# The second pass: a 128-row root spread, and scaled tokens in a second PSUM bank

### What does this kernel compute?

```python
# layer 0 (metaformer), x is (128, 128, 56, 56)
x = x + _L0_conv_ref(_ln_c(x), L0_conv_W)
t = _to_tokens(x)                      # (B, 3136 tokens, 128 channels)
t = t + _L0_ffn_ref(_ln_t(t), W, V, gamma, beta)
x = _from_tokens(t, x)

def _L0_ffn_ref(x, W, V, gamma, beta):
    Wx = einsum('bti,hi->bth', x, W)   # then batch norm over all B*T tokens
    def step(yt, wx_t):
        yt = sigmoid(wx_t + yt @ V.T)
        return (yt, yt)
    _, ys = scan(step, y0, swapaxes(Wx, 0, 1))
```

### Which lines change?

The root spread contracts over 128 rows instead of 2: its weights are -1/32 in rows 0 and 1 and zero in the others, and the other 126 rows of the two root buffers are filled with zeros by a DMA each. The scaled tokens (`xr`) move from SBUF to PSUM banks 2 and 3, one per chain; the multiply writes them there in step order, and the cast and the low part read them there. The roots keep banks 0 and 1 alone, so a spread waits for the multiply of the block before instead of that of two blocks before.

```diff
@@ -144,7 +144,7 @@
             return ctx.enter_context(nc.semaphore(name))
 
 
-        ARENA = 47060
+        ARENA = 46132
         arena = sb("arena", [128, ARENA])
         taken = [0]
 
@@ -195,7 +195,6 @@
         assert taken[0] <= XS1 + 2 * TOK
         chunk[1] = group_tokens()
 
-        xr = carve(CHAINS * BT * COLS).rearrange("p (h n) -> p h n", h=CHAINS)
         xr_h = carve(CHAINS * BT * COLS).bitcast(F16).rearrange("p (k h n) -> p k h n", k=2, h=CHAINS)
         xr_l = carve(CHAINS * BT * COLS).bitcast(F16).rearrange("p (k h n) -> p k h n", k=2, h=CHAINS)
         ys = carve(2 * BT * CHAINS * COLS).rearrange("p (k t h c) -> p k t h c", k=2, t=BT, h=CHAINS)
@@ -238,7 +237,8 @@
         pick_own = sb("pick_own", [128, 2 * TPI, 128], F16)
         sel_pair = sb("sel_pair", [128, 70])
         sel_one = sb("sel_one", [128, 63])
-        ones2 = sb("ones2", [2, 128], F16)
+        ones2 = sb("ones2", [128, 128], F16)
+        blank = sb("blank", [128, TN], F16)
         gam = sb("gam", [128, 1])
         bet = sb("bet", [128, 1])
         epsc = sb("epsc", [64, 1])
@@ -250,7 +250,8 @@
         both = [ctx.enter_context(nc.psum_tensor(f"banks{i}", [128, 2, 512], F32)) for i in range(4)]
         banks = [both[i // 2][:, i % 2, :] for i in range(8)]
         sums, rbank, ubank, cbank, zbank = banks[0], banks[1], both[1], both[2], banks[6:8]
-        rcbank, pre = [banks[0:2], banks[2:4]], [banks[4:6], banks[6:8]]
+        rcbank, pre = banks[0:2], [banks[4:6], banks[6:8]]
+        xr = [banks[2 + h][:, 0:BT * COLS] for h in range(CHAINS)]
         est, newton, ln = rs[0:64, :], nt[0:64, :], rd[0:64, :]
 
         s_param = sem("param_loaded")
@@ -300,6 +301,7 @@
         s_passa = sem("pass_a_over")
         s_ch = [sem(f"group_loaded{i}") for i in range(2)]
         s_rg = [sem(f"group_rstd_loaded{i}") for i in range(2)]
+        s_pad = sem("rstd_rows_padded")
         s_rc = sem("rstd_block_spread")
         s_xr = sem("scaled_block_ready")
         s_xrh = sem("scaled_block_high_ready")
@@ -428,6 +430,11 @@
                 sp.dma_start(rg[q % 2][0:2].rearrange("p b s t -> p b (s t)"),
                              rstd_dram[:, q * GROUP:(q + 1) * GROUP]).then_inc(s_rg[q % 2], 16)
 
+            def pad_group_rstd(q):
+
+                sp.dma_start(rg[q][2:128].rearrange("p b s t -> p (b s t)").rearrange("p (n t) -> p n t", t=TN),
+                             blank[2:128, :].unsqueeze(1).broadcast_to([126, GROUP * TOK // TN, TN])).then_inc(s_pad, 16)
+
             sp.wait_ge(s_x1st, 16 * OWN_PAIRS)
             for i in range(2):
                 sp.wait_ge(s_rst[i], 32 * OWN_PAIRS // 2)
@@ -436,9 +443,11 @@
             load_group_tokens(0)
             sp.wait_ge(s_ul, TPI * (max(p for p in range(PAIRS) if p % XSLOTS == 1) + 1))
             load_group_rstd(0)
+            pad_group_rstd(0)
 
             sp.wait_ge(s_passa, 1)
             load_group_rstd(1)
+            pad_group_rstd(1)
             load_group_tokens(1)
             for q in range(GROUPS):
 
@@ -665,14 +674,16 @@
             dve.memset(sums[:, :], 0.0).then_inc(s_fixed, 1)
             dve.memset(sel_one[:, :], 0.0).then_inc(s_fixed, 1)
             dve.memset(sel_pair[:, :], 0.0).then_inc(s_fixed, 1)
-            dve.memset(ones2[:, :], -1.0 / RSCALE).then_inc(s_fixed, 1)
+            dve.memset(ones2[:, :], 0.0).then_inc(s_fixed, 1)
+            dve.memset(blank[:, :], 0.0).then_inc(s_fixed, 1)
             dve.memset(xhl[:, :, :, :, 0:1], 0.0).then_inc(s_fixed, 1)
             dve.memset(zturn[:, :, 0:1], 1.0).then_inc(s_fixed, 1)
             dve.memset(epsc[0:32, :], EPS_C).then_inc(s_fixed, 1)
             dve.memset(epsc[32:64, :], EPS_T).then_inc(s_fixed, 1)
             dve.memset(msq[:, :, :], 0.0).then_inc(s_fixed, 1)
             dve.memset(less[:, :], -1.5).then_inc(s_fixed, 1)
-            dve.wait_ge(s_fixed, 10)
+            dve.wait_ge(s_fixed, 11)
+            dve.memset(ones2[0:2, :], -1.0 / RSCALE).then_inc(s_fixed, 1)
             dve.memset(sel_one[:, 31:32], 1.0 / C).then_inc(s_fixed, 1)
             dve.memset(sel_pair[0:HALF, 31:32], 1.0 / C).then_inc(s_fixed, 1)
             dve.memset(sel_pair[HALF:C, 31 + TPI:32 + TPI], 1.0 / C).then_inc(s_fixed, 1)
@@ -805,18 +816,18 @@
                     dve.wait_ge(s_rc, CHAINS * n + h + 1)
 
                     at_least(dve, s_xrl, CHAINS * (n - 1) + h + 1)
-                    dve.tensor_tensor(xr[:, h].rearrange("p (t c) -> p c t", t=BT),
+                    dve.tensor_tensor(xr[h].rearrange("p (t c) -> p c t", t=BT),
                                       chunk[q % 2][:, IPC * h:IPC * (h + 1), :, t0:t0 + BT].rearrange("p b s t -> p (b s) t"),
-                                      rcbank[n % 2][h][:, 0:BT * COLS].rearrange("p (c t) -> p c t", t=BT),
+                                      rcbank[h][:, 0:BT * COLS].rearrange("p (c t) -> p c t", t=BT),
                                       ALU.mult).then_inc(s_xr, 1)
 
                 at_least(dve, s_inj, n - 1)
                 for h in range(CHAINS):
                     dve.wait_ge(s_xr, CHAINS * n + h + 1)
-                    dve.tensor_copy(xr_h[:, n % 2, h], xr[:, h]).then_inc(s_xrh, 1)
+                    dve.tensor_copy(xr_h[:, n % 2, h], xr[h]).then_inc(s_xrh, 1)
                 for h in range(CHAINS):
                     dve.wait_ge(s_xrh, CHAINS * n + h + 1)
-                    dve.tensor_tensor(xr_l[:, n % 2, h], xr[:, h], xr_h[:, n % 2, h], ALU.subtract).then_inc(s_xrl, 1)
+                    dve.tensor_tensor(xr_l[:, n % 2, h], xr[h], xr_h[:, n % 2, h], ALU.subtract).then_inc(s_xrl, 1)
 
             for j in range(TICKS):
                 tick(j)
@@ -1017,13 +1028,14 @@
                 t0 = BT * (b % LIVE)
                 if (n % BPG, h) == (0, 0):
                     pe.wait_ge(s_rg[q % 2], 16 * (q // 2 + 1))
-                at_least(pe, s_xr, CHAINS * (n - 2) + h + 1)
-                pe.matmul(rcbank[n % 2][h][:, 0:BT * COLS], ones2[:, :],
-                          rg[q % 2][0:2, IPC * h:IPC * (h + 1), :, t0:t0 + BT].rearrange("p b s t -> p (b s) t"),
+                    pe.wait_ge(s_pad, 16 * min(q + 1, 2))
+                at_least(pe, s_xr, CHAINS * (n - 1) + h + 1)
+                pe.matmul(rcbank[h][:, 0:BT * COLS], ones2[:, :],
+                          rg[q % 2][:, IPC * h:IPC * (h + 1), :, t0:t0 + BT].rearrange("p b s t -> p (b s) t"),
                           start=True, stop=True).then_inc(s_rc, 1)
 
 
-            pe.wait_ge(s_fixed, 13)
+            pe.wait_ge(s_fixed, 15)
             for j in range(TICKS):
                 if j == FIRST_SCALED:
                     for h in range(CHAINS):
@@ -1092,7 +1104,7 @@
                     pe.wait_ge(s_one_x, 32 * (n // FBPC + 1))
 
                     at_least(pe, s_one_xr, n)
-                    pe.matmul(banks[1][:, 0:OWN * FB], ones2[:, :], one_rg[0:2, :, t0:t0 + FB],
+                    pe.matmul(banks[1][:, 0:OWN * FB], ones2[0:2, :], one_rg[0:2, :, t0:t0 + FB],
                               start=True, stop=True).then_inc(s_one_rc, 1)
                     pe.wait_ge(s_one_xr, n + 1)
                     at_least(pe, s_one_y, FB * n)
```

### What did one profiled run look like?

One profiled execution on the slowest core, in us unless ns is written; L12 is line 12 of the kernel. 1 busy time (PEld: TensorE's weight loads), 2 busy tenths in 40 slices (PEclk: granted clock), 3 DMA queues, 4 the chain that ended last, 5 costly groups with the idle time before them and its releaser, 6 DMA issues.

```text
span 2761.6 us, 51572 instructions; the slowest of 8 cores (2743.5 to 2761.6 us)
## 1 busy us (share of the span) xinstructions
PE 2529.8 (92%) x18284; PEld 1067.0 (39%) x18284; DVE 2382.2 (86%) x3492; ACT 1971.0 (71%) x3856; POOL 2196.2 (80%) x1657
## 2 busy tenths in 40 slices
PE   5999999999999999999999999999999999799996
PEld 1333333333333333333333333333333333366664
DVE  4677789999999999999999899998999999788885
ACT  4666667777777777777777777777777776466664
POOL 5677788988988889898898899998999886453444
PEclk9999999999999999999999999999999999899998
DMA  8988776666776666667666666666667652405522
GB/s 204 277 230 239 240 213 175 173 183 187 187 187 188 187 186 180 168 180 187 180 179 182 180 185 177 186 183 179 186 187 187 187 154 91 172 1 188 188 94 95
DMA packets 75017, 492.35 MB, mean 178 GB/s; under 512 B 9820, under 2 KB 11008, under 8 KB 60672
## 3 DMA queue, kind: packets, MB, share of 16 engines
q1 hardware_dynamic: 74760, 488.99, 63.8%
HBM read 437.27 MB, written 51.69 MB: 177 GB/s over the span
## 4 chain that ended last, share of the span: by engine, by line
POOL 57%; PE 24%; issue 15%; DVE 2%; DMA 1%; ACT 0%; POOLq 0%; SPq 0%; DVEq 0%; ACTq 0%
POOL arena L513 20%; POOL arena L341 15%; POOL arena L338 15%; PE banks L1066 6%; PE banks L928 4%; PE banks L1050 3%; PE banks L976 3%; POOL arena L518 2%; POOL arena L507 2%; POOL rstd L497 2%; PE banks L943 2%; PE banks L962 2%; PE banks L1021 2%; PE banks L915 1%; DMA band_dram<-arena 1%
## 5 line engine op out<-in xcount | busy, mean ns | idle before, releaser
L513 POOL TENSOR_TENSOR arena<-arena 128x896 f16<-128x896 f32 x448 | 857.0, 1913 | 36.3 <-ACT arena L615 36.0
L928 PE MATMUL banks<-arena,cw_all 64*128 64x448 f16 x7056 | 748.4, 354 | 50.7 <-DVE arena L747 50.7
L338 POOL TENSOR_TENSOR arena<-arena 128x448 f32<-128x448 f32 x440 | 501.5, 1140 | 287.5 <-ACT arena L589 282.5
L567 ACT ACTIVATE arena<-arena 128x896 f32<-128x896 f32 x448 | 425.3, 949 | 295.9 <-DVE arena L747 216.8
L764 DVE BATCH_NORM_STATS2 arena<-banks 128x6 f32<-128x448 f32 x896 | 517.7, 617 | 3.2 <-PE banks L943 1.9
L747 DVE TENSOR_TENSOR arena<-arena,banks 128x896 f32<-128x896 f32 x448 | 480.1, 1072 | 44.8 <-PE banks L928 26.4
L943 PE MATMUL banks<-arena,wc_h 128*128 128x448 f16 x1792 | 503.2, 363 | 2.9 <-POOL arena L513 2.0
L341 POOL TENSOR_TENSOR arena<-arena 128x448 f32<-128x448 f32 x440 | 501.0, 1139 | 0.0
L928 PEld LDWEIGHTS banks<-arena,cw_all 64*128 64x128 f16 x7056 | 321.1, 95 | 461.3 <-ACT arena L561 114.1
L755 DVE TENSOR_TENSOR arena<-arena,banks 128x896 f32<-128x896 f32 x448 | 483.3, 1079 | 7.9 <-PE banks L915 4.5
L962 PE MATMUL banks<-arena,sel_pair 128*32 128x448 f32 x896 | 429.1, 562 | 25.7 <-DVE arena L341 17.6
(11 more groups left out here) (128 smaller groups left out, 3289.5 us busy)
## 6 DMA issues: line engine op xcount, KB each, us to landing
arena<-x SPq DMA_DIRECT2D x64, 1792.0 KB, 8.7
arena<-x SPq DMA_DIRECT2D x124, 784.0 KB, 12.9
arena<-x SPq DMA_DIRECT2D x64, 1344.0 KB, 13.4
arena<-x SPq DMA_DIRECT2D x132, 448.0 KB, 11.0
arena<-x SPq DMA_DIRECT2D x124, 336.0 KB, 13.4
x_dram<-arena SPq DMA_DIRECT2D x8, 3136.0 KB, 19.6
arena<-x_dram SPq DMA_DIRECT2D x4, 6272.0 KB, 21.2
out_x<-arena SPq DMA_DIRECT2D x4, 6272.0 KB, 19.3
```

What stands on the lines that cost most here:

```text
L338: eng.tensor_tensor(sq_low[:, t.n % 2], sq_low[:, t.n % 2], sq_up, ALU.add).then_inc(s_q, 1)
L513: pool.tensor_tensor(ul[:, t.n % 3], xs[:, t.pair % XSLOTS, :, TN * t.g:TN * (t.g + 1)], uh[:, t.n % 3], ALU.subtract).then_inc(s_ul, 1)
L567: act.activation(x1sq[:, t.n % 2], xs[:, t.pair % XSLOTS, :, TN * t.g:TN * (t.g + 1)], ACT.Square).then_inc(s_sq1, 1)
L928: return pe.matmul(dst, w[half, tap, :], xhl[half, t.n % XHSLOTS, a, :, tap:tap + width], start=first, stop=last)
```

### How long did it take before?

| | |
|---|---|
| median time, three runs | 2765.17 us |
| profiled execution: its own time | 2763.74 us |
| span of its slowest core | 2761.6 us |
| PE, DVE, ACT, POOL busy, whole span | 92, 86, 71, 80% |
| 2500 to 2600 us (second pass): PE, DVE, ACT, POOL busy | 99.66, 85.93, 67.56, 38.01 us |
| granted TensorE clock there | 1.00 |
| multiply L808, 2450 to 2600 us: mean of one; idle before it, for the spread L1021 | 928 ns; 19.4 us in all |
| weight load of a projection after the start of the recurrence product ahead of it (2540.73 to 2540.93 us) | 0.20 us |
| the same for a root spread (2541.65 to 2542.05 us) | 0.40 us |

### Faster or slower?

The kernel now needs 1.2% less time.

The kernel after took 2730.66 us (median of 6 runs) against 2763.22 us (median of 6) before: a ratio of 0.9879, with a 95% interval from 0.9864 to 0.9895, about 33 us less.

A forecast was written before the change was run, and what follows sets the result against it. Second pass bound by TensorE's recurrence product alternating with ScalarE's sigmoid, not VectorE. 78 blocks times 0.43 saves 33.5 us, less about 4.5: 29 us, a few more if multiplies quicken; from 2765 to 2735 us, range 2724 to 2753.

The forecast's parts named there:

- The wait of the spreads: Second pass, TensorE: two 2-row root spreads cost about 0.43 us a block; 128 rows save 33.5 us over 78 blocks.
- VectorE's new work: Second pass: casts from PSUM add about 0.45 us a block, 3.2 to 3.65 us, less with cheaper writes; under 3.74 us.
- The rival that it named as the strongest: Second pass: spread's wait stays, PSUM multiplies and casts take VectorE to about 4.3 us a block; 2775 us; chance of slower 0.05.
- The losses: Second pass's group comparisons and the padding copies: about 4.5 us together, taken off the 33.5 us saved.
- that comparison: VectorE after each group: some 4 us, showing 1 to 2 us for each of three groups with work behind them.
- The padding: Copies of 3.2 MB each that start long before use: given 1 us.
- The single bank pair: Root spreads: asks only that a block's multiplies be over one block earlier than its successor's spread; said to be met.

### Why was the prediction right, and what it left out?

It said that the two root spreads cost 0.43 us in each of 78 blocks because their 2-row shape makes TensorE wait, that 128 rows would give this back, that VectorE would pay for casts from PSUM but stay just under the new pace, and that about 4.5 us would be lost again: 2735 us, range 2724 to 2753 (its terms, 2765 less 33.5 and plus 4.5, give 2736). Measured were 2730.66 us and a ratio of 0.9879 (0.9864 to 0.9895), against 2763.22 us before. The main cause is that each block of four steps became 0.44 us shorter, from 4.18 to 3.74 us, because TensorE no longer waits around the two spreads; that this gain could be kept is due to the tokens' move to PSUM, for a reason that the prediction didn't have.

- **The wait of the spreads: right, and it is the main cause.** With 64 rows instead of 128 in the otherwise changed kernel blocks stayed at 4.18 us (ratio 0.9995), so of the three row counts run only 128, that of the neighbouring products, avoids the wait. Two 2-row spreads back to back cost one pair of waits, not two: 0.51 us from the first one's weight load to the next recurrence load, against 0.31 us for one alone.
- **VectorE's new work: mis-sized, and its sign wrong where it matters.** The prediction took the cast from PSUM as the change's price, 3.65 us of free VectorE work a block, or less if the strided write got cheaper. The cast did rise, from 0.29 to 0.53 us in an unhindered row, but the multiply fell from 928 to 625 ns, and the free round is 3.20 against 3.18 us before: 0.02 us more, where 0.45 were set. The rival that it named as the strongest, multiplies and casts in PSUM that slow the kernel to 2775 us, had the danger on the wrong side.
- **The step that was missing: GpSimd.** The prediction priced VectorE from warming-up blocks, in which GpSimd adds nothing, and asked only whether the sum stays under the pace. Under GpSimd's adds an SBUF-to-SBUF cast stands still. With the 128-row spread alone the kernel got slower, by 1.00% (0.82 to 1.18%): blocks of 3.74 us at the start of each group, then 5.12 us, with two casts in 2.6 instead of 0.6 us. Without the adds the same kernel ran at 3.74 us in all groups, but for one block of 4.02. With the whole change but the tokens left in SBUF it ran at 5.12 us again. So the tokens in PSUM, which alone are worth nothing (0.9999), are what lets the row change pay: the cast and the low part then have an operand in PSUM, keep 612 to 625 ns under the adds, and the gain of 0.44 us a block stays. The prediction's number came out because the change held both parts, and to that extent by luck: by its reasoning the row change alone would have won as well, and that is false.
- **The losses: right in kind, set too high.** After each of three groups, where VectorE compares the warmed-up states, one long block costs 0.7 us more than before, 2.2 us in all, where 1 to 2 us each were set. The prediction had that comparison as 4 us of VectorE work; half of that is the same wait for GpSimd, as two of its operations took 1.34 and 1.32 us under the adds of the last block and 0.27 us without. In the kernel without adds, which also has two bank pairs, no boundary block was long. The padding, put at 1 us, doesn't show: the kernel with padding and a 64-row spread took as long as the one before, though 1 us is less than its interval of 0.9984 to 1.0005 can resolve. The single bank pair cost nothing at 4.18 us a block (with it and the tokens in PSUM, but 2-row spreads, the ratio was 0.9999). At 3.74 us it isn't clear of cost: after each comparison a spread's load waited 1.0 us for the multiply of the block before, a wait that two pairs would not have, and what they would have given there was not measured.
- **The rest.** 57 blocks at 0.436 us (50 between the adds, 7 before them) and 21 at the boundaries would be 34.0 us; less 2.2 us for the comparison and 0.3 us for a block of 4.01 us in the third group that is 31.5 us, against 33.4 us between the end of the first pass and the last add. The other 2 us lie in the seven blocks before the first add, most of it in the very first: it took 6.09 us before and 4.21 us after, and the granted clock from 2400 to 2450 us was 0.98 instead of 0.93. Over the eight cores this block took 4.09 to 6.18 us before and 3.68 to 4.85 us after. That this comes from the change isn't shown.

The Trainium skill, "SBUF — State Buffer", Who interferes with whom, says that casts in a two-port mode, and two-input operations with both inputs in SBUF, contend with GpSimd for a shared port pair, and one with at most one SBUF input outside those modes doesn't. The traces agree: with tokens in SBUF the cast took up to 1571 ns and the low part up to 1814, against 357 to 397 and 605 to 641 without adds, while the multiply with one PSUM input took at most 954 ns under the adds and at most 953 beside none. That the cast from SBUF runs in a two-port mode is inferred from its being quicker than the one from PSUM; no run shows the mode itself.

### What carries over to other kernels?

A small product between full ones can cost more than its columns: look whether its weight load starts late and is followed by idle "issue"; if so, try the row shape of its neighbours, zeros and all. Before a pace is raised, ask of every operation on VectorE not only how long it takes but what GpSimd does at that moment: an all-SBUF operation measured where GpSimd is silent can be measured too cheap, and blocks shorter by 0.44 us were enough to turn a hidden overlap into a lasting stall. Two such operations, in the comparison, still stand under the adds in the kernel after. Changes that are worth nothing, or less, alone can be worth 1.2% together, so test the parts apart before one is credited or dropped.

### What was not expected of the hardware?

- The stall keeps itself up. At 5.12 us a block each pair of casts begins about 0.5 us after the adds do, and lasts to their end; the late cast then delays the projection and with it the next block. Before the change the casts began about 0.4 us before the adds ended; only the first of each pair was longer (558 to 648 ns instead of about 380), and the blocks kept their 4.18 us.
- A VectorE write in step order, single fp32 values 448 bytes apart, took 928 ns for 448 columns into SBUF and 625 ns into PSUM, about as long as another two-input VectorE operation of 448 columns that writes PSUM took in the first pass (622 ns).
- The cast from SBUF takes 357 to 397 ns, from PSUM 612 to 625 ns, for 448 columns. The quicker one is the one that stalls under the adds.
